# Four graph layers, 32 samples: the loop written out, and the two kernels of a layer turned into one PSUM bank

**Profiler page.** How to read it: one execution, slowest core, us unless ns; L and a number is a source line. 1 busy time by engine, 2 the same in 40 slices (tenths; PEclk the granted TensorE clock), 3 DMA queues, 4 the chain that set the end, 5 groups by cost and what they waited for, 6 DMA issues and landing times.

```text
span 2088.6 us, 38883 instructions
## 1 busy us (share of the span) xinstructions
PE 1954.6 (94%) x14796; PEld 1436.8 (69%) x14796; DVE 1591.7 (76%) x4411; ACT 953.5 (46%) x1866; POOL 150.3 (7%) x206
## 2 busy tenths in 40 slices
PE   6879999999999999999999999999999899999997
PEld 3457777677776767777676777767677776767764
DVE  3367888787878878787887878788787877878765
ACT  2354544445444444544444454444445444444532
POOL 0000000000000000000000000000000000000000
PEclk8899999999999999999999999999999999999999
DMA  4100000000000000000000000000000000000000
GB/s 151 41 11 11 21 21 21 21 12 11 22 21 22 21 21 12 11 22 21 22 21 20 14 11 22 21 22 21 22 12 11 22 21 22 21 21 13 1 11 20
DMA packets 23786, 45.41 MB, mean 22 GB/s; under 512 B 2704, under 2 KB 2960, under 8 KB 23568
## 3 DMA queue, kind: packets, MB, share of 16 engines
q1 hardware_dynamic: 14864, 25.70, 3.6%
q10 hardware_dynamic: 8704, 16.78, 2.1%
HBM read 25.70 MB, written 16.78 MB: 20 GB/s over the span
## 4 chain that ended last, share of the span: by engine, by line
issue 44%; PE 31%; DVE 16%; POOL 4%; ACT 4%; DMA 0%; SPq 0%; POOLq 0%; DVEq 0%
PE bank_a L478 14%; PE bank_b L478 7%; PE bank_b L722 2%; PE bank_b L741 2%; PE bank_a L645 1%; DVE stats_b L918 1%; POOL rstd_a L1226 1%; DVE t_ln_a L942 1%; POOL rstd_b L1226 1%; DVE stats_a L918 1%; DVE xs_a L1001 1%; PE bank_b L549 1%; DVE hT_a L1005 1%; DVE t_ln_b L942 1%; DVE PTl_b L959 1%
## 5 line engine op out<-in xcount | busy, mean ns | idle before, releaser
L645 PE MATMUL bank_b<-w_vo_h,hT_b 128*128 128x512 f16 x512 | 168.0, 379 | 0.0
L645 PE MATMUL bank_a<-w_vo_h,hT_a 128*128 128x512 f16 x512 | 168.0, 379 | 0.0
L478 PE MATMUL bank_a<-hT_a,w_grav_h 128*128 128x256 f16 x640 | 113.4, 273 | 6.9 <-ACT hT_a L810 6.6
L478 PE MATMUL bank_b<-hT_b,w_grav_h 128*128 128x256 f16 x640 | 112.4, 275 | 3.7 <-DVE hT_b L1005 1.9
L478 PE MATMUL bank_b<-hT_b,w_lang_h 128*128 128x256 f16 x640 | 112.6, 273 | 0.0
L478 PE MATMUL bank_a<-hT_a,w_lang_h 128*128 128x256 f16 x640 | 112.3, 273 | 0.0
L645 PE MATMUL bank_a<-w_vo_l,hT_a 128*128 128x512 f16 x256 | 97.1, 379 | 0.0
L645 PE MATMUL bank_b<-w_vo_l,hT_b 128*128 128x512 f16 x256 | 97.1, 379 | 0.0
L478 PE MATMUL bank_a<-hT_a,zl_a 128*128 128x256 f16 x768 | 89.1, 273 | 0.0
L478 PE MATMUL bank_a<-hT_a,zg_a 128*128 128x256 f16 x768 | 89.1, 273 | 0.0
L478 PE MATMUL bank_b<-hT_b,zg_b 128*128 128x256 f16 x768 | 89.1, 273 | 0.0
(11 more groups left out here) (313 smaller groups left out, 5368.5 us busy)
## 6 DMA issues: line engine op xcount, KB each, us to landing
xin_a<-in_x SPq DMA_DIRECT2D x16, 512.0 KB, 3.2
xin_b<-in_x SPq DMA_DIRECT2D x16, 512.0 KB, 3.2
out<-xs_a ACTq DMA_DIRECT2D x16, 512.0 KB, 2.8
out<-xs_b ACTq DMA_DIRECT2D x16, 512.0 KB, 2.8
E_b<-in_L_gnn_W_lang SPq DMA_DIRECT2D x4, 512.0 KB, 5.8
t_ln_b<-in_L_gnn_W_grav SPq DMA_DIRECT2D x2, 512.0 KB, 6.2
KK_b<-in_L_gnn_W_grav SPq DMA_DIRECT2D x2, 512.0 KB, 6.8
r_b<-in_L_gnn_W_O SPq DMA_DIRECT2D x2, 512.0 KB, 6.6
```

Of the source, the lines that this page charges most:

```text
L478: mm = pe.matmul(to, left(a, t), right(b, t), start=start and n == 0, stop=stop and n == len(sums) - 1, skip_group_check=shared)
L645: mm = pe.matmul(bank[s][1 + half][:], hT[s][a][:, dt, half * P:(half + 1) * P], w[b][:, dt, :], start=dt == 0 and a == b, stop=dt == DT - ...
```

**Old kernel.**

| | us |
|---|---|
| time, median of 3 | 2093.49 (2093.05 to 2095.7) |
| profiled execution, own time | 2090.38 |
| its span | 2088.6 |
| TensorE busy | 1954.6 (94%) |
| VectorE busy | 1591.7 (76%) |
| ScalarE busy | 953.5 (46%) |
| granted TensorE clock, mean | 0.982 |

**Task.**

```python
def gnn_1_and_3(h, causal_mask, W_lang, W_grav, W_V, W_O, gate_logit, log_sigma):
    z_l, z_g, v = h @ W_lang.T, h @ W_grav.T, h @ W_V.T      # einsums over the last axis
    zn = z_l / max(norm(z_l), EPS)
    A_l = maximum(zn @ zn.T, 0) * not_eye
    A_g = exp(-d2(z_g) / (2 sigma^2)) * not_eye
    K_l = _row_stochastic_causal(A_l, causal_mask)           # A * mask / row sum
    K_g = _row_stochastic_causal(A_g, causal_mask)
    w_l = sigmoid(gate_logit)
    K = w_l * K_l + (1 - w_l) * K_g
    return (K @ v) @ W_O.T

h = relu(_layernorm(x)); x = x + L0(h)     # attention from two vectors wq, wk; adj as a weight
h = relu(_layernorm(x)); x = x + L1(h)     # gnn_1_and_3
h = relu(_layernorm(x)); x = x + L2(h)     # adj*adj applied over the rows, plus a bias
h = relu(_layernorm(x)); x = x + L3(h)     # gnn_1_and_3
```

**Change tried.** The 14 passes are written out in place of a hardware loop. VectorE's mixing step `K` is dropped. ScalarE scales the second kernel by its row sums too (`KG`, as `KL` does the first), and TensorE turns both onto one bank, the second added to the first. All lists are interleaved anew: TensorE's list is cut between passes before `Y` of sample a's layer 1 and no longer behind `S`, and in the head sample a's layer 0 stands behind the weights' steps. Of the lists, TensorE's loop and the heads of TensorE and ScalarE, where layer 0 of sample a moves, are shown.

```diff
@@ ORDER, "pe"
         "head": """
...
-            a0AH0 a0AH1 W6MR a0QK a0AT0 a0AT1 a0AT2 a0AT3 a0OT b0QA b0AH0 b0AH1 a1T b0QK a1G0 a1G1 a1L0 a1L1
-            a1GG a1GL a1TG a1V0 a1TL a1RL a1V1 b0AT0 a1KT a1V2 a1V3 b0AT1 a1Y0 a1Y1 b0AT2 b0AT3 b0OT a2S A0QA
+            W3MR W4SQ0 W4SQ1 W4SQ2 W4SQ3 W4MR W5SQ0 W5SQ1 W5SQ2 W5SQ3 W5MR W6TU W7PR0 W7PR1 W7PR2 W7PR3 W6MR
+            a0QA a0AH0 a0AH1 a0QK a0AT0 a0AT1 a0AT2 a0AT3 a0OT b0QA b0AH0 b0AH1 a1T b0QK a1G0 a1G1 a1L0 a1L1
...
         "loop": """
-            A0QA A0AH0 A0AH1 b1T A0QK b1G0 b1G1 b1L0 a3T b1L1 a3G0 a3G1 a3L0 a3L1 a3GG a3GL b1GG a3TG a3V0 a3TL
-            a3RL b1GL b1TG a3V1 b1V0 b1TL b1RL b1V1 a3KT a3V2 a3V3 b1KT b1V2 b1V3 a3Y0 a3Y1 b1Y0 b1Y1 A0AT0
-            A0AT1 A0AT2 A0AT3 B0QA A0OT b2S B0AH0 B0AH1 A1T A1G0 B0QK A1G1 A1L0 b3T A1L1 b3G0 b3G1 b3L0 b3L1
-            b3GG b3GL A1GG b3TG b3V0 b3TL b3RL A1GL A1TG b3V1 A1V0 A1TL A1RL A1V1 b3KT b3V2 b3V3 A1KT A1V2 A1V3
-            b3Y0 b3Y1 A1Y0 A1Y1 B0AT0 B0AT1 B0AT2 B0AT3 B0OT A2S""",
+            a1Y0 a1Y1 b0AT0 b0AT1 b0AT2 b0AT3 b0OT a2S A0QA A0AH0 A0AH1 b1T A0QK b1G0 b1G1 b1L0 a3T b1L1 a3G0
+            a3G1 a3L0 a3L1 a3GG a3GL a3TG b1GG a3V0 a3TL a3RL b1GL a3V1 b1TG b1V0 b1TL b1RL a3KT a3V2 a3V3 b1V1
+            b1KT b1V2 b1V3 a3Y0 a3Y1 b1Y0 b1Y1 A0AT0 A0AT1 A0AT2 A0AT3 A0OT b2S B0QA B0AH0 B0AH1 A1T A1G0 B0QK
+            A1G1 b3T A1L0 A1L1 A1GG b3G0 b3G1 b3L0 b3L1 b3GG b3GL A1GL A1TG b3TG b3V0 b3TL b3RL b3V1 A1V0 A1TL
+            A1RL A1V1 b3KT b3V2 b3V3 A1KT A1V2 A1V3 b3Y0 b3Y1""",
...
@@ ORDER, "act"
         "head": """
-            W0EX W0AD W0CO W0HI W1CO W1HI W2CO W3CO W3HI W4CO a0H0 a0H1 W4HI W5CO W5HI W6CO W7CO a0QK a0AH0
-            a0AH1 W7HI a0UV a0EV0 a0EV1 a0EH0 a0EV2 a0EH1 a0EV3 a0EH2 a0EH3 b0H0 b0H1 a0OM0 a0OM1 a0AT0 a0AT1
+            W0EX W0AD W0CO W0HI W1CO W1HI W2CO W3CO W3HI W4CO W4HI W5CO W5HI W6CO W7CO W7HI a0H0 a0H1 a0QK a0AH0
+            a0AH1 a0UV a0EV0 a0EV1 a0EH0 a0EV2 a0EH1 a0EV3 a0EH2 a0EH3 b0H0 a0OM0 a0OM1 b0H1 a0AT0 a0AT1 b0QK
...
@@ -357,7 +354,8 @@
         eg_done = signal("eg_done", 2)
         rdl_done = signal("rdl_done", 2)
         kl_done = signal("kl_done", 2)
-        K_done = signal("K_done", 4)
+        rdg_done = signal("rdg_done", 2)
+        kg_done = signal("kg_done", 2)
         v_ps = signal("v_ps", 4)
         vh_done = signal("vh_done", 4)
         vl_done = signal("vl_done", 4)
@@ -429,7 +427,7 @@
                     do(int(step[0] in "Bb"), i - int(step[0].islower()), int(step[1]), number)
 
             write("head", 1)
-            with eng.Fori(2, PAIRS) as i:
+            for i in range(2, PAIRS):
                 write("loop", i)
             write("tail", PAIRS)
 
@@ -648,11 +646,14 @@
                     mm.then_inc(v_ps[s], 1)
 
             def turn_k(s, j, layer, n):
-                for nt in range(CT):
-                    pe.wait_ge(K_done[s], K_done.at(j, CT * (layer // 2) + nt + 1))
-                    for mt in range(CT):
-                        mm = pe.transpose(bank[s][3][:, mt * C + nt * P:mt * C + (nt + 1) * P],
-                                          Kg[s][:, nt, mt * P:(mt + 1) * P], ident[:])
+                for part, (ready, K) in enumerate(((kl_done, Kl), (kg_done, Kg))):
+                    pe.wait_ge(ready[s], ready.at(j, layer // 2 + 1))
+                    for nt in range(CT):
+                        for mt in range(CT):
+                            mm = pe.matmul(bank[s][3][:, mt * C + nt * P:mt * C + (nt + 1) * P],
+                                           K[s][:, nt, mt * P:(mt + 1) * P], ident[:], is_transpose=True,
+                                           start=part == 0 and nt == 0 and mt == 0,
+                                           stop=part == 1 and nt == 1 and mt == 1, skip_group_check=True)
                 mm.then_inc(kt_ps[s], 1)
 
             def apply(s, j, layer, part):
@@ -843,6 +844,12 @@
                 for nt in range(CT):
                     a = act.activation(Kl[s][:, nt, :], Kl[s][:, nt, :], ACT.Copy, scale=rdeg[s][:, 0, nt:nt + 1])
                 a.then_inc(kl_done[s], 1)
+
+            def grav_normed(s, j, layer, n):
+                act.wait_ge(rdg_done[s], rdg_done.at(j, layer // 2 + 1))
+                for nt in range(CT):
+                    a = act.activation(Kg[s][:, nt, :], Kg[s][:, nt, :], ACT.Copy, scale=rdeg[s][:, 1, nt:nt + 1])
+                a.then_inc(kg_done[s], 1)
 
             def values_hi(s, j, layer, half):
                 act.wait_ge(v_ps[s], v_ps.at(j, 2 * (layer // 2) + half + 1))
@@ -901,7 +908,7 @@
             run(act, "act", {"EX": gate_exp, "AD": adj_split_hi, "CO": matrix_copy, "HI": matrix_hi,
                              "H": h_hi, "AH": adj_h_hi, "QK": q_k, "UV": u_v, "EV": exp_v, "EH": e_hi, "OM": out_even,
                              "AT": attended, "T": turned_hi, "L": project_hi("lang"), "G": project_hi("grav"),
-                             "CL": lang_copy, "CG": grav_copy, "EG": gauss, "KL": lang_normed, "V": values_hi, "KT": k_hi, "ST": store})
+                             "CL": lang_copy, "CG": grav_copy, "EG": gauss, "KL": lang_normed, "KG": grav_normed, "V": values_hi, "KT": k_hi, "ST": store})
             for s in range(2):
                 act.wait_ge(x_stored[s], x_stored.at(PAIRS, 0))
 
@@ -1068,15 +1075,7 @@
                 dve_chain.link(dve, a, s, j)
                 dve_chain.link(dve, dve.tensor_scalar(deg[s][:, 1, :], deg[s][:, 1, :], EPS, inv_gates[:, li, 1:2],
                                                       ALU.max, ALU.mult), s, j)
-                dve_chain.link(dve, dve.reciprocal(rdeg[s][:, 1, :], deg[s][:, 1, :]), s, j)
-
-            def mixture(s, j, layer, n):
-                li = layer // 2
-                dve.wait_ge(kl_done[s], kl_done.at(j, li + 1))
-                for nt in range(CT):
-                    a = dve.scalar_tensor_tensor(Kg[s][:, nt, :], Kg[s][:, nt, :], rdeg[s][:, 1, nt:nt + 1],
-                                                 Kl[s][:, nt, :], ALU.mult, ALU.add)
-                    a.then_inc(K_done[s], 1)
+                dve.reciprocal(rdeg[s][:, 1, :], deg[s][:, 1, :]).then_inc(rdg_done[s], 1)
 
             def values_lo(s, j, layer, half):
                 dve.wait_ge(vh_done[s], vh_done.at(j, 2 * (layer // 2) + half + 1))
@@ -1211,7 +1210,7 @@
                              "BS": statistics, "ST": mean_and_variance, "N": normalise, "H": h_lo, "AH": adj_h_lo, "QM": q_max, "Q": q_less,
                              "E": exponentials, "RS": sums, "OM": out_odd, "X": add_0, "T": turned_lo,
                              "L": project_lo("lang"), "G": project_lo("grav"), "DL": lang_norms, "DG": grav_norms,
-                             "RW": lang_rows, "RL": lang_kernel, "BG": grav_kernel, "K": mixture,
+                             "RW": lang_rows, "RL": lang_kernel, "BG": grav_kernel,
                              "V": values_lo, "KT": k_lo, "Y": add_1_3, "S": add_2})
 
         @block.gpsimd
```

More of the change, by code:

```diff
@@ L14 @@
 P = 128
-FRONT_STEPS, DVE_STEPS, ACT_STEPS = 3, 20, 1
+FRONT_STEPS, DVE_STEPS, ACT_STEPS = 3, 18, 1
 LN_EPS = 1e-5
@@ L44 @@
             W0AD W0MR W0SQ0 W0SQ1 W0SQ2 W0SQ3 W1MR W1SQ0 W1SQ1 W1SQ2 W1SQ3 W2MR W2TU W3PR0 W3PR1 W3PR2 W3PR3
-            W3MR W4SQ0 W4SQ1 W4SQ2 W4SQ3 W4MR W5SQ0 W5SQ1 W5SQ2 W5SQ3 a0QA W5MR W6TU W7PR0 W7PR1 W7PR2 W7PR3
-            a0AH0 a0AH1 W6MR a0QK a0AT0 a0AT1 a0AT2 a0AT3 a0OT b0QA b0AH0 b0AH1 a1T b0QK a1G0 a1G1 a1L0 a1L1
-            a1GG a1GL a1TG a1V0 a1TL a1RL a1V1 b0AT0 a1KT a1V2 a1V3 b0AT1 a1Y0 a1Y1 b0AT2 b0AT3 b0OT a2S A0QA
-            A0AH0 A0AH1 b1T A0QK b1G0 b1G1 b1L0 a3T b1L1 a3G0 a3G1 a3L0 a3L1 a3GG a3GL a3TG b1GG a3V0 a3TL a3RL
@@ L49 @@
[L49 to L52, removed]
-        "loop": """
-            A0QA A0AH0 A0AH1 b1T A0QK b1G0 b1G1 b1L0 a3T b1L1 a3G0 a3G1 a3L0 a3L1 a3GG a3GL b1GG a3TG a3V0 a3TL
-            a3RL b1GL b1TG a3V1 b1V0 b1TL b1RL b1V1 a3KT a3V2 a3V3 b1KT b1V2 b1V3 a3Y0 a3Y1 b1Y0 b1Y1 A0AT0
-            A0AT1 A0AT2 A0AT3 B0QA A0OT b2S B0AH0 B0AH1 A1T A1G0 B0QK A1G1 A1L0 b3T A1L1 b3G0 b3G1 b3L0 b3L1
-            b3GG b3GL A1GG b3TG b3V0 b3TL b3RL A1GL A1TG b3V1 A1V0 A1TL A1RL A1V1 b3KT b3V2 b3V3 A1KT A1V2 A1V3
-            b3Y0 b3Y1 A1Y0 A1Y1 B0AT0 B0AT1 B0AT2 B0AT3 B0OT A2S""",
+            W3MR W4SQ0 W4SQ1 W4SQ2 W4SQ3 W4MR W5SQ0 W5SQ1 W5SQ2 W5SQ3 W5MR W6TU W7PR0 W7PR1 W7PR2 W7PR3 W6MR
@@ new lines @@
+            a0QA a0AH0 a0AH1 a0QK a0AT0 a0AT1 a0AT2 a0AT3 a0OT b0QA b0AH0 b0AH1 a1T b0QK a1G0 a1G1 a1L0 a1L1
+            a1GG a1GL a1TG a1V0 a1TL a1RL b0AT0 a1V1 a1KT a1V2 a1V3 b0AT1 a1Y0 a1Y1 b0AT2 b0AT3 b0OT a2S A0QA
+            A0AH0 A0AH1 b1T A0QK b1G0 b1G1 b1L0 a3T b1L1 a3G0 a3G1 a3L0 a3L1 a3GG a3GL b1GG a3TG a3V0 a3TL a3RL
+            a3V1 b1GL b1TG b1V0 b1TL a3KT b1RL b1V1 a3V2 a3V3 b1KT b1V2 b1V3 a3Y0 a3Y1 b1Y0 b1Y1 A0AT0 A0AT1
+            A0AT2 A0AT3 A0OT B0QA b2S B0AH0 B0AH1 A1T B0QK A1G0 A1G1 A1L0 b3T A1L1 b3G0 b3G1 b3L0 b3L1 b3GG b3GL
@@ new lines @@
```

(69 more changed lines are left out.)

**Effect.** Faster: a run takes 0.87% less time than it did.

| | before | after |
|---|---|---|
| time, median, us | 2093.34 (2093.05 to 2095.7) | 2075.63 (2074.45 to 2076.91) |
| ratio, 95% interval | | 0.9913 (0.9896 to 0.993) |
| profiled execution, us / span | 2090.38 / 2088.6 | 2074.45 / 2072.7 |
| TensorE busy | 1954.6 | 1959.8 |
| VectorE busy | 1591.7 | 1538.5 |

The change saves 17.7 us. VectorE lost 53 us of work and ScalarE gained 61.

A forecast was written before the change was run, and what follows sets the result against it. TensorE was taken to bound the kernel; 28 us of turns and 5 in the head, less 27, 10 and 7 us of waits, gave -11 us, from 2093.5 to about 2082. It predicted 2081 us, between 2060 and 2102.

The forecast's parts named there:

- The sign and the total: Whole kernel: -11 us, 2081 us given; faster by over 0.2% with 0.62, within 0.2% with 0.17, slower with 0.21.
- TensorE bounds the loop: Loop pass of 122.5 us: TensorE busy 117.5, idle about 5; the sum is its added work and disappearing idle time.
- VectorE's stall at the pass top carries TensorE's wait for the attention output: Loop: VectorE's stall, 27.7 us over 13 passes, goes with most of TensorE's 43.3 us wait for sample b; saves about 27 us.
- The strongest counter-argument: Loop: the 3 us wait is the chain of reciprocals, scalings and turns itself, not the stall; no chance of its own given.
- that other case: Loop, if the wait is the chain itself: only some 12 us come back against 33, time about 2110 us.
- TensorE's own loop top: Top of each loop pass: TensorE's stall, estimated at a third of VectorE's, goes; saves about 10 us.
- The extra turns: Each layer: eight 128x128 turns instead of four cost TensorE 0.44 us more, about 28 us over 64 layers.
- The mixing step moved to ScalarE: In front of the turn: its successor runs beside the other kernel's; two waits, 9.9 and 5.5 us, about halve, saving 7 us.
- The head gives back 5 us: Head: sample a's first layer moves behind the last weight split, so its exponentials start some 5 us later.

**Why the prediction was right, and which of its terms were not.**

The main cause of the gain is the loop written out. Alone it brings 58.6 us (2095.8 to 2037.2 us); the rest of the change gives back some 40 of them. The sign and the total were forecast (-11 us, with 2081 given; -17.7 measured, 2075.6), but the total hides terms that missed in opposite directions, by 8 to 38 us each, so that it came so near is in good part luck.

- **TensorE bounds the loop, so count its added work and its lost idle time.** This held. VectorE was relieved of 53 us of work, and with the steps in the old order no gain of it showed. The loop pass is 121.9 us by twelve of them, close to the 122.5 of the one window that was read, and TensorE idles 5.2 us in it.
- **VectorE's stall at the pass top carries TensorE's wait for the attention output, 27 us.** Right in mechanism: the wait fell from 43.3 to 12.6 us, that is by 31 us, and with the loop written out on VectorE alone the kernel got 34.9 us faster. The strongest counter-argument, that the wait is the chain of reciprocals and scalings itself, holds for the 0.8 us a pass that stay. The sum for that other case was off: to 2093.5 us, with 28 and 5 us added and 12 coming back it gives some 2114 us and not 2110, and the 12 was not worked out; the terms that it leaves standing, 10 and 7, make 17.
- **TensorE's own loop top, about 10 us, estimated from VectorE's.** Mis-sized, and not read from a row of TensorE. With VectorE's loop gone and TensorE's kept it shows as 1.3 us in each of 13 passes, 16.6 us. In the kernel before it shows in four passes only (4.7 us), in which the clock stayed at 1.00; in the other nine the granted clock fell behind the long wait (to 0.50 in the pass that was read, a 512-column matmul taking 0.63 us in place of 0.38), and the slowed matmuls stand where the loop top would. Either way the stretch from sample b's turns to the next pass's first matmul takes 5.2 to 5.7 us against 3.9 with the loop written out: 1.5 us a pass, 20 us in all. Writing the other engines' loops out as well brought 24 us. In all, the written-out loop was put at 37 us and measured 58.6; 31 us of it are the shorter wait and 20 this stretch, and the rest has no single row. The clock's fall, which the prediction did not name, costs little by itself, some 0.3 us in each of the nine passes beyond what the loop top alone would.
- **The extra turns, 28 us at 0.44 us a layer.** Right in kind, a little high: with the turns doubled and nothing else added the kernel took 20.3 us more, 0.36 us by the length of the loop pass for a layer. Eight turns took 1.04 us where four had taken 0.60, the 0.44 forecast; where the four took 0.83 us, with waits for the mixing step among them, doubling added only 0.21.
- **The mixing step moved to ScalarE wins 7 us of waits.** This is the step that failed. It priced the second scaling only by the two waits in front of the turn, which did fall, from 15.4 to some 5 us, and took ScalarE for free, as it was busy 46%. In the old order the turning with its second scaling cost 51.2 us, 31 more than the turns: ScalarE stands waiting for the row sums of one sample while the other sample's copy stands behind it in its list, and TensorE then waited 14.2 us for that sample's inverse norms where it had waited 0.5.
- **The new interleaving.** The prediction gave it no term in the loop. It shortened the loop pass of the written-out kernel with both turns from 121.3 us in the old order to 119.3, and the time from the first to the last of sample a's attention turns by 29 us. ScalarE puts sample b's copy ahead of a's second scaling there, and TensorE's wait for b's inverse norms is gone; all lists changed together, and how much this one exchange brings was not tried.
- **The head gives back 5 us.** Right in mechanism, too small: sample a's first exponentials came 7.3 us later (121.60 to 128.90), and with the first layer of sample a woven back into the weights' preparation the kernel after took 2063.6 us, 12.0 less. The tail, from the last such turn to the end, is 7.0 us longer after than before; 2 of them are there with the loop written out alone, and what makes the other 5 was not tried.

In sum: -59 for the loop, +20 for the turns, +31 for what the second scaling brings in the old order, -29 for the new order in the loop, +10 for the head and +5 for the tail, together -22, by differences of runs from several chip sessions, between which the kernel before itself moved by 2.5 us; the change measured -17.7. By the spans of the profiled executions alone it closes: 52.2 us less with the loop written out, 50.5 more with both kernels turned in the old order, 14.2 less with the new order, head and tail, 15.9 less in all.

**What to carry to other kernels.**

The top of this hardware loop cost VectorE 2.1 us a pass and TensorE 1.1 to 1.6, and it costs the kernel where an engine that others wait for stands at it; look for a wait with "issue" as its releaser that comes once a pass. When a change bundles such a gain with others, price them apart: here the loop written out alone, at 2037.2 us, is 38 us better than the whole change. Work moved to an engine that is half idle was not free here, as the engine stood waiting for its input ahead of another sample's step; look for such a step in its list before you place the new work.

**What the runs showed of the hardware.**

- At the top of the loop VectorE stood 2.1 us a pass (27.7 us in 13 passes) and TensorE 1.3 us (16.6 us in 13), waiting for nothing in the profile; with the loop written out both rows are gone. The Trainium skill, "Runtime: NRT & Kernel Launch", section on instruction fetch mechanics, says that a taken branch to a target outside the fetched pages forces a fetch before execution goes on. The stalls agree with that; no run here separated the fetch from the loop's register work.
- The queues that carry instructions moved 2.93 MB with the loop and 2.36 MB with it written out: writing out 14 passes did not add to what is fetched.
- A wait of 3.07 to 3.35 us on TensorE stood in each of the 13 loop passes of the kernel before. Behind nine of them the granted clock fell to half for about 3 us, with the engine busy; behind the other four, of 3.07 to 3.23 us, it stayed at 1.00. In the kernel after with its loop put back the waits were 2.7 to 3.2 us, and the clock fell behind all 13. So the length of the idle time does not tell by itself whether the clock falls. Waits of 0.8 us at the same place left the clock at 1.00 in every pass.
- TensorE's loop top did not show as idle time in the nine passes in which the clock had fallen, and did, 1.1 to 1.2 us, in the four at full clock, and in all 13, 1.1 to 1.6 us, when VectorE's longer stall and the half clock were gone. Taking the longer of two stalls away can uncover the shorter.
